# A graph layer's edge stage: one of the 64 gathers in each block, issued row by row from SyncE

## Chip, cores and metric

The kernel runs on one core of one Trainium2 chip. The metric is the device time of one execution in microseconds (us), the median over several executions. TensorE is PE (its weight loads PEld), VectorE is DVE, ScalarE is ACT, GpSimd is POOL and SyncE is SP. A letter q behind an engine (SPq) marks its instruction queue: register operations, waits and DMA issues.

## What is computed

The inputs are 6,250 nodes of 256 features, 206,250 edges of 128 features, and for each edge a source and a destination; the edges come sorted by destination.

```
def reference(x, src, dst, edge_attr_128, W_node, b_node, W_edge, b_edge, W_out, b_out):
    h = relu(layernorm(x))
    node_t = h @ W_node + b_node
    edge_t = edge_attr_128 @ W_edge + b_edge
    messages = node_t[src] * edge_t
    aggregated = segment_sum(messages, dst, num_segments=6250)
    return x + (aggregated @ W_out + b_out)
```

## The kernel before, in words

**Node stage.** A first stage of some 73 us normalises x, multiplies it by W_node and stores the result to HBM as `node_table` (line 244; the last piece line 258). SP issues these stores and all loads of this stage.

**Edge stage.** Edges are cut into tiles of 128. Eight tiles make one edge load (`load_edges`, line 266: 128 x 1024 float32, 512 KB, from `edge` into one of the two slots of `e_sb`). Two edge loads make a turn of 16 tiles (8 pairs of tiles), and four turns make a block of 64 tiles. There are NBLK = 25 blocks and one turn more. For each pair of tiles:

- ACT puts the bias into a bank of `ps_E` (line 401), and PE adds edge_attr @ W_edge to it (`edge_product`, line 816);
- the 256-float rows node_table[src] of each tile are fetched into `gathered` by one indirect DMA per tile, issued by POOL (line 329, `gather`), one row per partition at the indices in `src_stage`;
- DVE multiplies the two into `msg` (`multiply`, line 608), and builds the one-hot matrix `sel` (line 585);
- PE sums msg by destination with `sel` (`sum_pair`, line 830) into `ps_A`, which DVE adds into `aggT` (`flush`, line 617).

**What orders it.** Every engine has its own hand-written order, and they meet in semaphores. PE's products run two pairs ahead of its sums. POOL issues a group of four gathers once `msg_ready` tells that the buffers' former rows are used. SP issues edge load g once PE has used up load g-2 (the wait on `edge_mm` in line 268). In blocks 2 to 24 SP also loads two tiles of x for the output (`x_res`, line 278) after the first two edge loads. The last two tiles of each block (62 and 63) don't need POOL in the edge stage: POOL fetched their rows of x during the node stage (line 316, `raw`), and each block computes their node rows on PE. So POOL issues 62 gathers in a block: four turns of 16, less two.

**What the change touches on SP.** Before, SP has in a block eight edge loads and one x load, each with the register operations of its address (lines 268, 269, 277, 278), and the loop's own instructions in line 281, from block 2 on. Line 287 reads one flag from SBUF into a register (TENSOR_LOAD) after the loop. DVE does such a read for each flush, at line 612.

## Time and profile before

| | |
|---|---|
| median of 3 runs | 2053.44 us (2052.55 to 2056.73) |
| the profiled execution, its own time | 2053.22 us |
| its span, first to last instruction | 2051.4 us |
| busy: PE / PEld / POOL / DVE / ACT | 85% / 75% / 75% / 46% / 28% |
| mean granted TensorE clock | 0.939 of full speed |
| mean DMA traffic | 169 GB/s |
| the chain that ended last | POOL 25%, issue 23%, DMA 20%, PE 19%, DVE 9% |

The span is some 1.8 us shorter than the execution's own time. Busy shares count instructions that the engine executes; the issuing of DMAs, register operations and waits don't count, so SP has no busy share at all and must be read from its queue's rows. A busy PE isn't a PE at its peak, since matmuls are pipelined. In the chain, "issue" is time in which the engine waited for nothing that the profile shows, here mostly the pause between two of POOL's indirect DMAs.

### The profile page before, as it was taken

The numbers are of one execution on the slowest core, as the hardware profiler recorded it, in microseconds if no ns is written. First come the engines' busy times: TensorE is split into PE (matmuls) and PEld (weight loads), VectorE is DVE, ScalarE is ACT, GpSimd is POOL, SyncE is SP. The second block draws the span as 40 slices with busy tenths as digits, with TensorE's granted clock in tenths as the row PEclk, the third lists the DMA queues.
The fourth block names the chain that finished last, engine by engine and source line by source line (L and its number), as shares of the span: only waits on it lengthen the run. The fifth ranks groups of instructions, "written<-read, shape, count | busy, mean of one in ns | idle before, by whom it ended". The sixth has DMA issues, their size and how long they took to land.

```text
span 2051.4 us, 35845 instructions
## 1 busy us (share of the span) xinstructions
PE 1734.8 (85%) x10471; PEld 1535.5 (75%) x10471; DVE 948.1 (46%) x2107; ACT 583.5 (28%) x1027; POOL 1535.4 (75%) x1622
## 2 busy tenths in 40 slices
PE   8879889888898887898888898798788898788887
PEld 6668778777787777787777787787677787677776
DVE  6455444444444444444444444444444454444443
ACT  6522222222222222222222222232222222222221
POOL 7677777777777777777777777777777777777774
PEclk9989999999999899999999999999999999999998
DMA  8745555555555555545555555555555555545553
GB/s 299 254 141 168 170 157 167 167 166 167 166 164 169 167 159 174 165 157 177 156 167 175 160 166 167 165 167 167 165 166 167 167 163 171 166 156 177 163 160 114
DMA packets 127777, 347.53 MB, mean 169 GB/s; under 512 B 30770, under 2 KB 45340, under 8 KB 127644
## 3 DMA queue, kind: packets, MB, share of 16 engines
q0 software_dynamic: 77376, 211.39, 35.0%
q1 hardware_dynamic: 44012, 128.92, 18.1%
q10 hardware_dynamic: 6256, 6.03, 0.9%
q14 instruction: 120, 0.98, 0.1%
q8 instruction: 13, 0.21, 0.0%
HBM read 333.39 MB, written 12.82 MB: 169 GB/s over the span
## 4 chain that ended last, share of the span: by engine, by line
POOL 25%; issue 23%; DMA 20%; PE 19%; DVE 9%; DVEq 5%; POOLq 0%; ACT 0%; SPq 0%; ACTq 0%
POOL gathered L329 25%; DMA gathered<-node_table,src_stage 19%; PE ps_A L830 10%; PE ps_E L816 7%; DVE msg L608 6%; DVEq L612 3%; DMA x_ring<-in_x 1%; PE ps_E L790 1%; DVE aggT L617 1%; DVEq L617 0%; DVEq L607 0%; DVE stat L488 0%; PE ps_E L780 0%; PE ps_B L857 0%; PE ps_B L839 0%
## 5 line engine op out<-in xcount | busy, mean ns | idle before, releaser
L329 POOL DMA_INDIRECT gathered<-node_table,src_stage x1562 | 1484.5, 950 | 481.5 <-issue 416.1
L830 PEld LDWEIGHTS ps_A<-sel,msg 128*128 128x128 f32 x6448 | 877.0, 202 | 422.4 <-issue 246.9
L830 PE MATMUL ps_A<-sel,msg 128*128 128x80 f32 x6448 | 886.6, 283 | 299.3 <-DVE msg L608 298.4
L816 PE MATMUL ps_E<-we_sb,e_sb 128*128 128x256 f32 x3224 | 899.8, 404 | 0.0
L401 ACT COPY ps_E<-bias 128x512 f32<-128x512 f32 x802 | 472.9, 590 | 1417.3 <-DVE msg L608 1414.8
L608 DVE TENSOR_TENSOR msg<-ps_E,gathered 128x512 f32<-128x512 f32 x781 | 536.2, 687 | 622.1 <-DMA gathered<-node_table,src_stage 579.8
L816 PEld LDWEIGHTS ps_E<-we_sb,e_sb 128*128 128x128 f32 x3224 | 582.3, 200 | 51.4 <-issue 0.5
L585 DVE TENSOR_TENSOR sel<-ps_I,rel 128x320 f32<-128x320 f32 x403 | 194.3, 482 | 132.5 <-issue 128.9
L617 DVE TENSOR_TENSOR aggT<-aggT,ps_A 128x160 f32 x403 | 129.7, 322 | 271.0 <-PE ps_A L830 193.7
L857 PE MATMUL ps_B<-wn_sb,hT_sb 128*128 128x256 f32 x200 | 63.6, 475 | 0.0
L316 POOL DMA_INDIRECT raw<-in_x,src_early x50 | 47.4, 948 | 15.1 <-issue 15.1
L857 PEld LDWEIGHTS ps_B<-wn_sb,hT_sb 128*128 128x128 f32 x200 | 45.9, 241 | 7.4
L839 PE MATMUL ps_B<-wo_sb,aT_sb 128*128 128x256 f32 x192 | 48.2, 396 | 1.7 <-ACT aT_sb L477 1.7
L790 PE MATMUL ps_E<-wn_sb,hT_sb 128*128 128x256 f32 x196 | 48.9, 394 | 0.0
L839 PEld LDWEIGHTS ps_B<-wo_sb,aT_sb 128*128 128x128 f32 x192 | 35.7, 196 | 6.0 <-ACT aT_sb L477 1.9
L790 PEld LDWEIGHTS ps_E<-wn_sb,hT_sb 128*128 128x128 f32 x196 | 36.5, 196 | 4.8
L621 DVE COPY src_stage<-src_all 128x16 int32 (+1 forms) x100 | 18.7, 187 | 31.3 <-ACT aT_sb L423 31.3
L370 ACT ACTIVATE gathered<-x_ring,nmr,rstd 128x256 f32<-128x256 f32 x49 | 26.5, 589 | 12.6 <-DVE nmr L502 12.6
L412 ACT ACTIVATE x_ring<-raw,raw_shift,raw_scale 128x256 f32 (+1 forms) x50 | 27.2, 591 | 0.0
L780 PE MATMUL ps_E<-ident,gathered 128*128 128x128 f32 x98 | 16.6, 296 | 10.3 <-ACT gathered L370 10.0
L511 DVE TENSOR_TENSOR msg<-ps_E,bias 128x512 f32<-128x512 f32 (+1 forms) x25 | 16.7, 668 | 17.5 <-PE ps_E L790 17.5
L780 PEld LDWEIGHTS ps_E<-ident,gathered 128*128 128x128 f32 x98 | 12.3, 150 | 16.0 <-issue 9.6
(67 smaller groups left out, 248.5 us busy)
## 6 DMA issues: line engine op xcount, KB each, us to landing
e_sb<-in_edge SPq DMA_DIRECT2D x202, 512.0 KB, 3.9
gathered<-node_table,src_stage POOLq DMA_INDIRECT x1562
x_ring<-in_x SPq DMA_DIRECT2D x12, 512.0 KB, 6.3
node_table<-msg SPq DMA_DIRECT2D x24, 256.0 KB, 4.9
x_ring<-in_x SPq DMA_DIRECT2D x23, 256.0 KB, 5.5
out<-out_sb ACTq DMA_DIRECT2D x23, 256.0 KB, 4.6
raw<-in_x,src_early POOLq DMA_INDIRECT x50
src_all<-in_src SPq DMA_DIRECT2D x1, 704.0 KB, 6.2
```

The lines of the kernel that those rows point to most:

```text
L316: pool.indirect_dma_start(out=raw[:, r, :], out_offset=None, in_=x, in_offset=bass.IndirectOffsetOnAxis(ap=src_early[:, r:r + 1], axis=0)) ...
L329: pool.indirect_dma_start(out=gathered[:, s, j, :], out_offset=None, in_=node_table, in_offset=bass.IndirectOffsetOnAxis(ap=src_stage[:, c ...
L401: nc.scalar.copy(ps_E[j % 4][0:TE], bias2[0:TE, 1, :, :]).then_inc(seeded, 1)
L585: nc.vector.tensor_tensor(sel[:, u % 2, :, :], ps_I[:, 0:WIN].unsqueeze(1).to_broadcast([P, 4, WIN]), rel[:, bass.ds(16 * i + 4 * u, 4)].u ...
L608: nc.vector.tensor_tensor(msg[:, q, :, :], ps_E[q][:], rows, ALU.mult).then_inc(msg_ready, 1)
L612: at = dve.value_load(base_all[0:1, bass.ds(4 * i + u, 1)], min_val=0, max_val=N - 1)
L617: nc.vector.tensor_tensor(aggT[:, :, bass.ds(at, WIN)], aggT[:, :, bass.ds(at, WIN)], ps_A[u % 2][:, :, 0:WIN], ALU.add).then_inc(flushed, 1)
L790: last = nc.tensor.matmul(ps_E[v % 2][:, t, :], hT_sb[:, v % 2, 2 * t + h, :], wn_sb[:, h, :], start=(h == 0), stop=(h == H - 1))
L816: last = nc.tensor.matmul(ps_E[j % 4][0:TE, t, :], e_sb[:, (j // 4) % 2, c * TE:(c + 1) * TE], we_sb[:], start=False, stop=True, skip_grou ...
L830: last = nc.tensor.matmul(ps_A[u % 2][:, h, 0:WIN], msg[0:TE, j % 4, t, h * P:(h + 1) * P], sel[0:TE, u % 2, 2 * r + t, :], start=(r == 0 ...
L839: last = nc.tensor.matmul(sums[:, t * D:(t + 1) * D], turned(h, t), wo_sb[:, h, :], start=(h == 0), stop=(h == H - 1))
L857: last = nc.tensor.matmul(ps_B[:, t * D:(t + 1) * D], hT_sb[:, 0, 2 * t + h, :], wn_sb[:, h, :], start=(h == 0), stop=(h == H - 1))
```

## The change

Tile 61 of each of the blocks 1 to 24 is no longer gathered by POOL. SP fetches its 128 rows into a buffer of its own, `hand` (two slots), one plain DMA of one row (256 floats, 1 KB) each. The row numbers come from HBM in the form of one line of 128 per block, `src_hand`, into one partition (`hand_idx`), and from there eight at a time into SP's registers. SP issues the rows of block b+1 during block b, 16 after each edge load. POOL now issues 61 gathers in each of these blocks. In DVE's product of the pair with tile 61 the one operation of 512 columns becomes two of 256, with a wait for the 128 rows between them. The scratch `far_sel`, which serves a branch that isn't taken with these inputs, moves into a free part of `x_ring`. The diff, cut to its core:

```
+        hand = sb("hand", [P, 2, D])
+        hand_idx = x_ring[0:1, 2, 2, :].bitcast(I32).rearrange("a (z p) -> a z p", z=2)
...
-            def edge_block(b, first=0):
-                for c in range(first, 4):
-                    load_edges(4 * b + c, 0)
-                    load_edges(4 * b + c, 1)
-                    if c == 0 and not (isinstance(b, int) and b < 2):
-                        sp.wait_ge(out_ready, b - 1)
-                        sp.dma_start(x_res, rows_of(x, 2 * b - 4, 2)).then_inc(x_res_loaded, 16)
-            edge_block(0, 1)
-            edge_block(1)
-            with sp.Fori(2, NBLK) as b:
-                edge_block(b)
+            def load_hand_indices(b, z):
+                sp.dma_start(hand_idx[:, z, :], src_hand[bass.ds(b, 1), :]).then_inc(hand_idx_loaded[z], 16)
+
+            def fetch_rows(z, first, rows=16):
+                for p in range(first, first + rows, 8):
+                    _, at = nc.values_load_multi_w_load_instructions(
+                        hand_idx[0:1, z, p:p + 8], engines=[nc.sync.engine], min_val=0, max_val=N - 1,
+                        skip_runtime_bounds_check_because="src holds row numbers of x")
+                    for k in range(8):
+                        sp.dma_start(hand[p + k:p + k + 1, z, :], node_table[bass.ds(at[k], 1), :]
+                                     ).then_inc(hand_landed[z], 16)
+
+            def edge_block(b, z, turns):
+                static = isinstance(b, int)
+                if not (static and b < 2):
+                    sp.wait_ge(msg_ready, 32 * b - 1)
+                sp.wait_ge(hand_idx_loaded[1 - z], 16 * turns)
+                if not (static and b in (0, NBLK - 1)):
+                    load_hand_indices(b + 2, z)
+                for c in range(4):
+                    for s in range(2):
+                        if not (static and b == 0 and c == 0):
+                            load_edges(4 * b + c, s)
+                        if (c, s) == (0, 1) and not (static and b < 2):
+                            sp.wait_ge(out_ready, b - 1)
+                            sp.dma_start(x_res, rows_of(x, 2 * b - 4, 2)).then_inc(x_res_loaded, 16)
+                        if not (static and b == NBLK - 1):
+                            fetch_rows(1 - z, 32 * c + 16 * s)
+            load_hand_indices(1, 1)
+            load_hand_indices(2, 0)
+            for z in range(4):
+                sp.wait_ge(node_stored[z], 16 * stores_in(z))
+            edge_block(0, 0, 1)
+            edge_block(1, 1, 1)
+            with sp.Fori(1, NBLK // 2) as p:
+                edge_block(2 * p, 0, p + 1)
+                edge_block(2 * p + 1, 1, p + 1)
+            edge_block(NBLK - 1, 0, NBLK // 2 + 1)
...
-                    gather(b, c, 1, 6 if c == 3 else 8)
+                    gather(b, c, 1, 8 if c < 3 else 6 if isinstance(b, int) and b == 0 else 5)
...
-                nc.vector.tensor_tensor(msg[:, q, :, :], ps_E[q][:], rows, ALU.mult).then_inc(msg_ready, 1)
+                if (c, u, r) == (3, 3, 0) and hand_turn:
+                    z, turns = hand_turn
+                    nc.vector.tensor_tensor(msg[:, q, 0, :], ps_E[q][:, 0, :], gathered[:, s, 2 * q, :], ALU.mult)
+                    dve.wait_ge(hand_landed[z], 16 * P * turns)
+                    nc.vector.tensor_tensor(msg[:, q, 1, :], ps_E[q][:, 1, :], hand[:, z, :], ALU.mult).then_inc(msg_ready, 1)
+                else:
+                    nc.vector.tensor_tensor(msg[:, q, :, :], ps_E[q][:], rows, ALU.mult).then_inc(msg_ready, 1)
```

On SP, in the loop over the blocks, an edge load stood beside the next one before (ISA is the address arithmetic; line 268 belongs to the wait):

```order
L268 ISA
L269 ISA
L269 DMA e_sb<-in_edge 128x1024
L268 ISA
L269 ISA
L269 DMA e_sb<-in_edge 128x1024
```

With the change the same place reads (lines of the changed kernel):

```order
L272 ISA
L273 ISA
L273 DMA e_sb<-in_edge 128x1024
L281 TENSOR_LOAD x_ring
L285 ISA
L285 DMA hand<-node_table 1x256
L285 ISA
L285 DMA hand<-node_table 1x256
```

Behind each edge load there now stand two groups of one TENSOR_LOAD and eight pairs of ISA and row DMA (two of these pairs are shown), and only then the next edge load: 16 TENSOR_LOADs and 128 row DMAs in a block.

On DVE, at the end of a block's last turn, the change has:

```order
L616 TENSOR_TENSOR sel<-ps_I,rel 128x320
L633 REGISTER_ALU
L640 REGISTER_ALU
L643 TENSOR_TENSOR msg<-ps_E,gathered 128x256
L645 TENSOR_TENSOR msg<-ps_E,hand 128x256
L651 ISA
L651 TENSOR_LOAD base_all
```

The two products of 256 columns stand where one of 512 stood.

## Rows read from the trace of the kernel before

**Rows 1.** Time line of POOL, 947 to 954 us (start, duration, idle before)

```profile
947.85 0.95 POOL L329 DMA_INDIRECT gathered<-node_table,src_stage  x1 [0.30 <-issue]
949.10 0.95 POOL L329 DMA_INDIRECT gathered<-node_table,src_stage  x1 [0.30 <-DVE msg L608]
950.35 0.94 POOL L329 DMA_INDIRECT gathered<-node_table,src_stage  x1 [0.30 <-issue]
```

**Rows 2.** Source line 281 on SP: durations ns min/median/max, first and last start us

```profile
L281 SPq FUSED_REGOPS  x23: 68/68/82, 213.5 to 1923.7; - x23
L281 SPq ALU_OP  x23: 37/37/37, 292.0 to 2000.9; - x23
L281 SPq COMPARE_BRANCH  x23: 40/45/53, 292.0 to 2000.9; - x23
```

**Rows 3.** Waits, whole span: us in total, times, longest

```profile
DVE msg L608 <- DMA gathered<-node_table,src_stage: 579.8, 274, 11.2
POOL gathered L329 <- issue: 416.1, 1366, 0.3
...
POOL gathered L329 <- DVE msg L608: 59.1, 194, 0.3
```

**Rows 4.** Windows of one block: PE, PEld, DVE, ACT, POOL busy, clock, DMA share, GB/s

```profile
1000.00:1077.74 77.74, 65.35 (x405) 57.78 (x404) 35.59 (x77) 21.18 (x37) 58.85 (x63) 0.96 0.54 165
```

**Rows 5.** SP's own waits

```profile
SPq L269 <- PE ps_E L816: 1806.6, 200, 19.7
```

**Rows 6.** Source lines 268 and 269 on SP

```profile
L268 SPq FUSED_REGOPS  x161: 52/55/66, 226.6 to 1993.1; - x161
...
L269 SPq DMA_DIRECT2D e_sb<-in_edge x200: 327/333/351, 88.4 to 2021.2; - x100
L269 SPq FUSED_REGOPS  x184: 37/43/53, 225.7 to 2000.3; - x184
L269 SPq MOVE e_sb<-in_edge x184: 29/29/38, 225.8 to 2000.4; - x184
```

**Rows 7.** Time line of SP, 70 to 100 us

```profile
70.11 0.32 SPq L258 DMA_DIRECT2D node_table<-msg  x1
70.47 0.45 SPq L259 DMA_DIRECT2D dst_i<-in_dst  x1
70.96 0.46 SPq L260 DMA_DIRECT2D src_all<-in_src  x1
71.46 1.08 SPq L233 DMA_DIRECT2D bias<-in_b_out  x2
72.59 0.58 SPq L262 DMA_DIRECT2D wo_sb<-in_w_out  x1
73.22 0.68 SPq L264 DMA_DIRECT2D x_ring<-in_x  x1
88.41 8.38 SPq L269 DMA_DIRECT2D e_sb<-in_edge  x2
```

**Rows 8.** Source line 299 (106 partitions) and line 258 (128 partitions) on SP

```profile
L299 SPq DMA_DIRECT2D out<-msg x1: 332/332/332, 2047.1 to 2047.1; - x1
...
L258 SPq DMA_DIRECT2D node_table<-msg x1: 320/320/320, 70.1 to 70.1; - x1
```

**Rows 9.** TENSOR_LOAD on SP, on ACT and on DVE (source lines 287, 464, 612)

```profile
L287 SPq TENSOR_LOAD <-far_flag x1: 737/737/737, 2021.6 to 2021.6; - x1
...
L464 ACTq TENSOR_LOAD <-redo_flag x1: 473/473/473, 2023.6 to 2023.6; - x1
...
L612 DVEq TENSOR_LOAD <-base_all x403: 299/305/550, 85.5 to 2036.3; - x135
```

**Rows 10.** Source line 278 on SP, and its ALU_OP of line 277

```profile
L278 SPq FUSED_REGOPS  x23: 75/79/79, 233.9 to 1943.8; - x23
L278 SPq MOVE x_ring<-in_x x23: 29/29/29, 234.0 to 1944.0; - x23
L278 SPq DMA_DIRECT2D x_ring<-in_x x23: 383/384/384, 234.1 to 1944.0; - x23
...
L277 SPq ALU_OP  x23: 37/37/48, 233.9 to 1943.8; - x23
```

**Rows 11.** DMA issues: KB each, median us to landing; and the queue of ACT's and SP's stores

```profile
q10 hardware_dynamic: 6256, 6.03, 0.9%
...
e_sb<-in_edge SPq DMA_DIRECT2D x202, 512.0 KB, 3.9
...
src_early<-in_src_raw SPq DMA_DIRECT2D x1, 25.0 KB, 1.8
```

More of the change, by code:

```diff
@@ L5, with gnn_program @@
 QUAD = 4 * TE
-def gnn_program(nc, x, src, src_raw, dst, base, edge, w_node, b_node, w_edge, b_edge, w_out, b_out, out):
+def gnn_program(nc, x, src, src_raw, src_hand, dst, base, edge, w_node, b_node, w_edge, b_edge, w_out, b_out, out):
     import concourse.bass as bass
@@ L181, in gnn_program @@
         raw_landed = sem("raw_landed")
+        hand_idx_loaded = [sem(f"hand_idx_loaded{z}") for z in range(2)]
+        hand_landed = [sem(f"hand_landed{z}") for z in range(2)]
         raw_stats = sem("raw_stats")
@@ L591, in landed, with multiply @@
                 if (s, h) == (1, 1):
-                    return 224 * b + (224 if c == 3 else 64 * c + 64)
+                    if isinstance(b, int) and b == 0:
+                        return 224 if c == 3 else 64 * c + 64
+                    return 208 * b + (224 if c == 3 else 64 * c + 80)
                 return 64 * (4 * b + c + 1)
-            def multiply(b, c, u, r):
+            def multiply(b, c, u, r, hand_turn):
                 i = 4 * b + c
@@ L659, in finish_block, with edge_block @@
                 add_x(out_ready)
-            def edge_block(b, turns=4, last_quad=3):
+            def edge_block(b, hand_turn=None, turns=4, last_quad=3):
                 done = not (isinstance(b, int) and b < 2)
@@ L667, in edge_block @@
                         for r in range(2):
-                            multiply(b, c, u, r)
+                            multiply(b, c, u, r, hand_turn)
                             if r == 0 and not (isinstance(i, int) and i == 0 and u == 0):
@@ L703, in _ @@
             dve.wait_ge(idx_loaded, 32)
-            edge_block(1)
-            edge_block(2)
-            with dve.Fori(3, NBLK) as b:
-                edge_block(b)
+            edge_block(1, (1, 1))
+            edge_block(2, (0, 1))
+            with dve.Fori(0, (NBLK - 3) // 2) as p:
+                edge_block(2 * p + 3, (1, p + 2))
+                edge_block(2 * p + 4, (0, p + 2))
             dve.wait_ge(flag_ready, 1)
@@ L710, in _ @@
             redo = dve.value_load(redo_flag[0:1, 0:1], min_val=0, max_val=N)
-            edge_block(NBLK, 1)
+            edge_block(NBLK, turns=1)
             flush(IT - 1, 2)
@@ L919, in _ @@
                         ).then_inc(last_mm, 1)
-_INS = ["x", "src", "src_raw", "dst", "base", "edge", "w_node", "b_node", "w_edge", "b_edge", "w_out", "b_out"]
+_INS = ["x", "src", "src_raw", "src_hand", "dst", "base", "edge", "w_node", "b_node", "w_edge", "b_edge", "w_out", "b_out"]
 def by_tile(rows, tiles, pad):
@@ L949 @@
     src_raw = src_cols.reshape(128, blocks + 1, 64)[:, :blocks, 62:64].reshape(128, 2 * blocks)
+    src_hand = np.zeros((blocks + 2, 128), src.dtype)
+    src_hand[:blocks] = src_cols.reshape(128, blocks + 1, 64)[:, :blocks, 61].T
     edge = np.zeros((tiles * TE, k), edge_attr.dtype)
@@ L952 @@
     edge = edge.reshape(tiles // TPG, TPG * TE, k).transpose(0, 2, 1)
-    values = (x_rows, src_cols, src_raw, by_tile(dst, tiles, -1), dst[::QUAD].reshape(1, quads), edge,
+    values = (x_rows, src_cols, src_raw, src_hand, by_tile(dst, tiles, -1), dst[::QUAD].reshape(1, quads), edge,
               L0_gnn_W_node, L0_gnn_b_node, L0_gnn_W_edge, L0_gnn_b_edge, L0_gnn_W_out, L0_gnn_b_out)
```

4 lines of the change are left out of this document (2 added, 2 removed).

## Prediction, made before the run

> **What bounds the kernel now.** I read the time line of POOL first. It issues indirect DMAs without a break, one each 1.25 us: 0.95 us for the instruction and 0.30 us of pause that nothing ends but the issue itself [rows 1]. 62 of them make 77.5 us. The loop rows on SP give the length of a block: 22 blocks lie between the first and the last start, (1923.7 - 213.5) / 22 = 77.74 us [rows 2]. So a block is POOL's 62 gathers and 0.24 us more. The waits agree: DVE's largest wait is for the gathered rows, 579.8 us, while POOL waits for DVE 59.1 us in all, and 416.1 us are its own issue pauses [rows 3]. The window of one block shows who would be next: PE is busy for 65.35 of 77.74 us, DVE for 35.59, and the DMA engines are at 0.54 [rows 4]. PE is thus the next bound of the engines that compute, 12 us away. SP does next to nothing: of the span it spends 1806.6 us waiting at its edge loads [rows 5]. But that says only that ten DMA issues a block are cheap. The change gives it 138.
>
> **The part removed.** One indirect DMA of 62: 1.25 us a block [rows 1], in 24 blocks 30 us. POOL's block becomes 77.74 - 1.25 = 76.49 us. That is all that the change can win, and only if SP needs less than that for its own block.
>
> **The part added on SP.** Its price per row is built from the same kind of instruction in the edge loads [rows 6]: address arithmetic 43 ns, a MOVE that stands before each DMA at a register address 29 ns, the DMA's issue 333 ns. Between neighbouring instructions lie some 40 ns (70.11 + 0.32 to 70.47, and 70.47 + 0.45 to 70.96) [rows 7], three times for a row: 43 + 29 + 333 + 120 = 525 ns. 128 rows: 67.2 us.
>
> Could the issue of one row be cheaper, having one partition in place of 128? The trace has no such DMA. The nearest is the last store, 106 partitions at 332 ns, beside 320 ns for 128 partitions [rows 8]: the issue doesn't get shorter with an odd, smaller shape. Upward, the issue with a further dimension costs 384 ns [rows 10], and issues that follow each other at once cost 0.45 us and more, where the issuer seems to be held by the transfer before it [rows 7]. The row loads have 0.19 us of register work between them and little to move, so I take 333 ns, and keep 0.32 to 0.45 us as bounds; below 0.32 us nothing in the trace speaks for it, but nothing excludes it.
>
> The 16 register reads of eight values: SP's only TENSOR_LOAD took 737 ns for one value, ACT's 473 ns, DVE's 305 ns in the median [rows 9]. I take SP's own, with a gap 0.777 us, and nothing more for seven further values of one contiguous piece: 16 x 0.777 = 12.4 us. Bounds: 0.345 us each (5.5 us), and above about 1.2 us each (19 us), if each further value costs some tens of ns. The Trainium skill, "DMA: Bandwidth & Descriptors", section "Latency and other measured facts", gives a floor of about 600 ns for such a load; an estimate by that figure would be 16 x 0.64 = 10.2 us, and the forecast below would be some 52 us lower. The one row of SP that this trace has lies above that figure, and the row decides.
>
> The rest of SP's block, as rows show it: eight edge loads of 525 + 55 + 40 ns = 0.62 us [rows 6], 5.0 us; the x load 37 + 79 + 29 + 384 + 4 x 40 = 0.69 us [rows 10]; the new load of 128 row numbers as an edge load, 0.6 us; the loop's three instructions once in two blocks, 0.1 us [rows 2].
>
> **The waits added.** At a block's start SP waits until DVE has used `hand` in the last pair but one of the block, tile 61, before it overwrites it. The last edge load of a block needs 3.9 us to land [rows 11]; then three pairs at PE's 65.35 / 32 = 2.04 us [rows 4] and one product, 0.7 us: 10.7 us after its issue. SP itself is through with its 16 rows 0.37 + 16 x 0.525 + 2 x 0.777 = 10.3 us after it. The wait is then 0.4 us. Queued behind it stand the next edge load and the rows; that makes it a part of SP's chain. DVE's wait for `hand_landed` costs nothing in either case: the rows of block b+1 are issued during block b, and tile 61 comes at the end of block b+1, some 70 us later. DVE's two half products cost a few tenths of a us more, once a block, under DVE's 42 us of idle time a block [rows 4].
>
> **The sum.** SP's block: 67.2 + 12.4 + 5.0 + 0.7 + 0.6 + 0.1 + 0.4 = 86.4 us, against 76.49 us of POOL. So SP becomes the bound. Edge loads are in the same queue, 16 rows behind each other, so each of them comes when SP gets there, 10.8 us after the one before, and PE, DVE and POOL are paced by it.
>
> Along the time line: SP ends its node stage at 73.9 us [rows 7]. With 1.8 us for the row numbers (the landing of the smallest load) [rows 11] the rows begin at 75.8 us. Blocks 0 and 1 have constant addresses for the edge loads (0.37 us each) and no x load: 67.2 + 12.4 + 6 x 0.37 = 81.8 us and, with eight loads and the row numbers, 83.0 us. Blocks 2 to 23: 22 x 86.4 = 1900.8 us. SP is then at 2141.4 us, and the last edge load of block 23 was issued at about 2130.7 us. Before, that load stood at about 1923.0 us, just ahead of the last loop start [rows 2], and the span ended 128.4 us later. With block 24 at POOL's 61 gathers that is 127.2 us: a span of 2257.9 us. The profiled execution took 1.8 us more than its span, and its 2053.22 us are the median of the runs but for 0.2 us. **Forecast: 2260 us**, 10% slower.
>
> The edges of this case: 10 ns on each row are 3072 x 0.01 = 31 us. A DMA issue of 384 ns makes it 2417 us, TENSOR_LOADs at ACT's price 2159 us, at DVE's 2094 us. So its own range is 2094 to 2417 us.
>
> **Rivals.**
>
> *1. SP is fast enough, POOL stays the bound: faster.* It decides at 128 r + 16 t = 76.49 - 6.4 = 70.1 us, r a row and t a register read with their gaps. With t = 0.777 a row must stay under 0.450 us, a DMA issue under 0.26 us; with t = 0.345 the issue may take 0.31 us. For it speaks that no one-partition DMA is in the trace, and that the MOVE and the gaps may be partly hidden when such instructions come in long series. Against it: of the issues shown, of four shapes, none is under 320 ns in the median [rows 6 to 8, 10]. Its price is 24 x 1.25 = 30 us: 2023 us. PE's 65.35 us a block would not stop it. Chance 0.20.
>
> *2. The issue is dearer in series.* At the 0.45 us of an issue right behind another [rows 7] a row costs 0.642 us, 3072 x 0.117 = 359 us more: about 2620 us. For it: issues right behind each other do cost more here. Against it: the loads behind which that was seen move 128 to 700 KB, a row 1 KB. Chance 0.07.
>
> *3. The rows pile up on one DMA engine.* If the rows land one after another, each needing the 1.8 us of the smallest load seen [rows 11], 128 of them take 230 us a block, and with it the edge loads behind them in the same queue: 24 x (230 + 19 - 77.7) = 4110 us more, some 6200 us. The point from which this decides is a row's own time above 0.525 us. Against it: the store queue's packets, of 1 KB in the main, take 0.9% of 16 x 2051.4 us for 6256, 47 ns each [rows 11]; at that rate 128 rows are 6 us of one engine, beside a share of 0.54. Behind this stands a rule of the Trainium skill, same page, section "Why a DMA increments its semaphore by 16 and not by 1": the number of DMA engines that a copy uses divides its slowest dimension that isn't 1, and they are the lowest-numbered ones. No row here can show on which engine a packet ran. Chance 0.03.
>
> *4. No change.* SP's block would have to fall within 0.2 us of 77.74 us. Chance 0.02.
>
> **How the numbers follow.** The likeliest case has 0.68, and gives the 2260 us. The range leaves out rivals 2 and 3 and the tip of the main case, and takes in rival 1: 2020 to 2420 us. A measurement of this kernel tells a difference of about 0.2% (4 us) from none. Faster by more: 0.20; within: 0.02; slower by more: 0.68 + 0.07 + 0.03 = 0.78.
>
> **What the profile after would show.** If I am right: the row DMAs on SP at 0.33 us in distances of 0.525 us without long gaps, TENSOR_LOADs at about 0.74 us, SP's waits at the edge loads nearly gone, pairs of loop turns 173 us apart, POOL's wait for DVE grown to some 10 us a block, DVE waiting for PE and PE's weight loads for edge data. Wrong is it if the rows' issue is at 0.26 us or less with POOL still at one gather each 1.25 us all through, or if the TENSOR_LOADs of eight values cost over 1.2 us.

## Result and profile after

The change makes the kernel **faster**: 2025.82 us in the median of four runs (2023.01 to 2028.15), beside 2053.74 us for the kernel before in the same rounds (2052.55 to 2056.73). The ratio is 0.9855 (95% interval 0.9842 to 0.9869), 1.45% less. The forecast was 2260 us; what happened is rival 1, priced at 2023 us. The profiled execution took 2023.01 us, its span is 2021.1 us, the mean granted clock 0.932 (0.939 before).

The page of the changed kernel, its first and fifth part (lines have moved: POOL's gather is L360 now, PE's products L856, DVE's product L647 and, for the pair with tile 61, L643 and L645):

```profile
PE 1728.7 (86%) x10471; PEld 1564.2 (77%) x10471; DVE 936.4 (46%) x2131; ACT 584.7 (29%) x1027; POOL 1510.4 (75%) x1598
...
L360 POOL DMA_INDIRECT gathered<-node_table,src_stage x1538 | 1459.5, 949 | 477.6 <-issue 419.1
```

POOL has 24 gathers less than the 1562 of before, and each still takes 949 ns. Its time line has kept its pace, one gather each 1.25 us with nothing but the issue between them (start, duration, idle before), as in [rows 1]:

```profile
1001.03 0.94 POOL L360 DMA_INDIRECT gathered<-node_table,src_stage  x1 [0.30 <-issue]
1002.28 0.94 POOL L360 DMA_INDIRECT gathered<-node_table,src_stage  x1 [0.30 <-issue]
```

What SP pays for a row and for a register read, and its edge loads (source lines 285, 281 and 273: ns min/median/max, first and last start); the last row is the end of SP's loop of two blocks:

```profile
L285 SPq FUSED_REGOPS  x3072: 37/37/51, 81.8 to 1913.0; - x192
L285 SPq MOVE hand<-node_table x3072: 29/29/37, 81.9 to 1913.1; - x192
L285 SPq DMA_DIRECT2D hand<-node_table x3072: 224/228/569, 82.0 to 1913.1; - x192
...
L281 SPq TENSOR_LOAD <-x_ring x384: 707/778/1401, 81.0 to 1908.9; - x192
...
L273 SPq DMA_DIRECT2D e_sb<-in_edge x200: 327/362/689, 98.1 to 1992.4; - x100
...
L310 SPq ALU_OP  x11: 41/41/41, 384.4 to 1913.4; - x11
```

A row's DMA is issued in 228 ns, where I had taken 333 ns. From the first to the last of eleven loop ends lie 20 blocks: (1913.4 - 384.4) / 20 = 76.45 us a block, where POOL's 61 gathers at 1.25 us make 76.25 us. Before it was 77.74 us [rows 2].

SP's time line through one block's end and the next one's start (start, duration; register work isn't shown, so a gap is register work, a read or a wait):

```profile
1064.79 0.36 SPq L273 DMA_DIRECT2D e_sb<-in_edge  x1
1066.07 7.29 SPq L285 DMA_DIRECT2D hand<-node_table  x16
1076.02 0.23 SPq L277 DMA_DIRECT2D x_ring<-in_src_hand  x1
1076.55 0.36 SPq L273 DMA_DIRECT2D e_sb<-in_edge  x1
```

Where no x load and no such wait lies between, an edge load mostly comes 8.9 to 9.4 us after the one before. At this block's end SP is through with its rows at 1073.36 and stands for 2.66 us, all but some 0.4 us of it the wait for DVE's use of `hand`. The waits, over the whole span (us in total, times, longest):

```profile
DVE msg L647 <- DMA gathered<-node_table,src_stage: 237.9, 113, 10.9
PE ps_E L856 <- DMA e_sb<-in_edge: 217.7, 101, 6.1
...
DVE msg L647 <- PE ps_E L856: 144.6, 70, 6.7
...
POOL gathered L360 <- DVE msg L647: 50.4, 156, 2.5
```

and SP's own:

```profile
SPq L273 <- PE ps_E L856: 73.7, 12, 12.3
...
SPq L277 <- DVE msg L645: 23.0, 11, 4.3
```

Two things have turned over on the way. SP's 1806.6 us of waiting at the edge loads [rows 5] have become 73.7 us: SP is at work nearly all the time and its edge loads are late, so PE now waits 217.7 us for edge data, in 101 places, about every second load. And DVE, which used to wait 579.8 us for gathered rows [rows 3], waits only 237.9 us for them and 144.6 us for PE (33.4 us before). Yet POOL's wait for DVE is no longer than before (50.4 against 59.1 us [rows 3]), so all this lateness fits under POOL's 76.25 us. The window of one block (columns as in [rows 4]):

```profile
1000.00:1076.20 76.20, 65.20 (x406) 59.43 (x405) 34.92 (x78) 21.20 (x38) 57.61 (x62) 0.93 0.56 169
```

The chain of work that ended last shows the same closeness. SP's queue, of which it held 0% before, is now its largest part, and POOL has fallen from 25% to 11%:

```profile
SPq 29%; PE 23%; issue 19%; DMA 13%; POOL 11%; DVE 3%; DVEq 1%; ACT 0%; POOLq 0%; ACTq 0%
```

Read alone, this line would say that SP has become the bound. Two chains of nearly equal length look like that as well, and only a run without the rows can tell the two cases apart (experiment 2).

### The profile page after: what moved, and what is told of

The parts are those of the page before. It is cut to its first block, busy times and chain, and to the rows that moved or that the text cites. A ratio compares the mean times of both kernels' runs of the same rounds, so it can differ in the third digit from the quotient of the medians.

```text
span 2021.1 us, 45477 instructions
## 1 busy us (share of the span) xinstructions
PE 1728.7 (86%) x10471; PEld 1564.2 (77%) x10471; DVE 936.4 (46%) x2131; ACT 584.7 (29%) x1027; POOL 1510.4 (75%) x1598
## 4 chain that ended last, share of the span: by engine, by line
SPq 29%; PE 23%; issue 19%; DMA 13%; POOL 11%; DVE 3%; DVEq 1%; ACT 0%; POOLq 0%; ACTq 0%
SPq L285 19%; POOL gathered L360 11%; PE ps_E L856 10%; PE ps_A L870 9%; DMA e_sb<-in_edge 7%; SPq L281 6%; DMA gathered<-node_table,src_stage 4%; SPq L273 2%; DVE msg L647 1%; PE ps_B L897 1%; DMA x_ring<-in_x 1%; PE ps_E L830 1%; DVEq L651 1%; SPq L301 0%; DMA x_ring<-in_src_hand 0%
## 5 line engine op out<-in xcount | busy, mean ns | idle before, releaser
L360 POOL DMA_INDIRECT gathered<-node_table,src_stage x1538 | 1459.5, 949 | 477.6 <-issue 419.1
L856 PE MATMUL ps_E<-we_sb,e_sb 128*128 128x256 f32 x3224 | 926.1, 412 | 230.7 <-DMA e_sb<-in_edge 217.7
L870 PEld LDWEIGHTS ps_A<-sel,msg 128*128 128x128 f32 x6448 | 895.9, 202 | 112.3 <-issue 52.1
L870 PE MATMUL ps_A<-sel,msg 128*128 128x80 f32 x6448 | 871.8, 281 | 42.8 <-DVE msg L647 40.5
L856 PEld LDWEIGHTS ps_E<-we_sb,e_sb 128*128 128x128 f32 x3224 | 587.9, 202 | 303.6 <-issue 193.5
L647 DVE TENSOR_TENSOR msg<-ps_E,gathered 128x512 f32<-128x512 f32 x757 | 518.0, 684 | 386.4 <-DMA gathered<-node_table,src_stage 237.9
L897 PE MATMUL ps_B<-wn_sb,hT_sb 128*128 128x256 f32 x200 | 52.9, 411 | 0.0
L897 PEld LDWEIGHTS ps_B<-wn_sb,hT_sb 128*128 128x128 f32 x200 | 39.9, 211 | 5.0
L879 PEld LDWEIGHTS ps_B<-wo_sb,aT_sb 128*128 128x128 f32 x192 | 35.7, 196 | 6.2 <-ACT aT_sb L508 2.1
L660 DVE COPY src_stage<-src_all 128x16 int32 (+1 forms) x100 | 19.2, 192 | 30.6 <-ACT aT_sb L454 30.6
```

Of the source, the lines that this page charges most:

```text
L360: pool.indirect_dma_start(out=gathered[:, s, j, :], out_offset=None, in_=node_table, in_offset=bass.IndirectOffsetOnAxis(ap=src_stage[:, c ...
L647: nc.vector.tensor_tensor(msg[:, q, :, :], ps_E[q][:], rows, ALU.mult).then_inc(msg_ready, 1)
L856: last = nc.tensor.matmul(ps_E[j % 4][0:TE, t, :], e_sb[:, (j // 4) % 2, c * TE:(c + 1) * TE], we_sb[:], start=False, stop=True, skip_grou ...
L870: last = nc.tensor.matmul(ps_A[u % 2][:, h, 0:WIN], msg[0:TE, j % 4, t, h * P:(h + 1) * P], sel[0:TE, u % 2, 2 * r + t, :], start=(r == 0 ...
L879: last = nc.tensor.matmul(sums[:, t * D:(t + 1) * D], turned(h, t), wo_sb[:, h, :], start=(h == 0), stop=(h == H - 1))
L897: last = nc.tensor.matmul(ps_B[:, t * D:(t + 1) * D], hT_sb[:, 0, 2 * t + h, :], wn_sb[:, h, :], start=(h == 0), stop=(h == H - 1))
```

## The experiments

Three readings of the result were to be told apart. POOL's gathers alone set the time, and the rows are free, with room to spare; or the rows cost something, and the gather saved is worth more than shows; or the rows are free, but SP is just short of being the bound. A separate question was what the price of a row's issue hangs on. The experiments ran on several chips, so each is told by its ratio to the kernel before on its own chip.

### 1. The rows without the gather saved

```
-                    gather(b, c, 1, 8 if c < 3 else 6 if isinstance(b, int) and b == 0 else 5)
+                    gather(b, c, 1, 6 if c == 3 else 8)
...
-                    nc.vector.tensor_tensor(msg[:, q, 0, :], ps_E[q][:, 0, :], gathered[:, s, 2 * q, :], ALU.mult)
                     dve.wait_ge(hand_landed[z], 16 * P * turns)
-                    nc.vector.tensor_tensor(msg[:, q, 1, :], ps_E[q][:, 1, :], hand[:, z, :], ALU.mult).then_inc(msg_ready, 1)
+                    nc.vector.tensor_tensor(msg[:, q, :, :], ps_E[q][:], rows, ALU.mult).then_inc(msg_ready, 1)
```

> SP fetches the 128 rows a block as in the change, but POOL gathers all 62 tiles and DVE uses POOL's. Theory (POOL's count of gathers sets the block, SP has a few us to spare): no change against the kernel before, 2053 us within 4 us, POOL at one gather each 1.25 us. Rival (the rows and the late edge loads cost something of their own that the saved gather more than pays for): 2060 us or more, and then the gather saved would be worth over 30 us.

Measured: 2057.33 against 2056.89 us, ratio 0.9999 (0.9990 to 1.0009). The loop ends on SP:

```profile
L310 SPq ALU_OP  x11: 41/41/41, 384.2 to 1937.3; - x11
```

(1937.3 - 384.2) / 20 = 77.66 us a block, as before. 3072 row DMAs, 384 register reads and the late edge loads cost nothing that can be measured while POOL has 62 gathers.

### 2. The gather saved without the rows

```
+            nc.vector.memset(hand[:], 0.0)
...
-                        if not (static and b == NBLK - 1):
-                            fetch_rows(1 - z, 32 * c + 16 * s)
...
-                    dve.wait_ge(hand_landed[z], 16 * P * turns)
```

> POOL gathers 61 tiles, nobody fetches the rows of tile 61 (its messages are multiplied by zeros), and SP does what it did before. Theory (POOL sets the block): 2053 - 30 = 2023 us, the same as the change within 4 us. Rival (SP's rows hold the change back): under 2018 us here.

Measured: 2027.56 against 2056.89 us, ratio 0.9862 (0.9844 to 0.9880), which is the change's own 0.9855 within the intervals. DVE's product is split in two here as well. The loop ends of this kernel are line 299, and SP idles at its edge loads again:

```profile
L299 SPq ALU_OP  x11: 37/37/37, 366.7 to 1895.0; - x11
```

```profile
SPq L273 <- PE ps_E L845: 1785.3, 200, 17.8
```

(1895.0 - 366.7) / 20 = 76.42 us a block, against 76.45 us with the rows. So the gain is POOL's alone, and the rows are free here too: the reading by which they cost something falls by these two runs.

### 3. and 4. More rows on SP: where is the edge?

Rows fetched a second time into a free buffer, in groups of eight with one register read each: three groups a block (24 rows), or one.

```
+SLOTS = (1, 4, 6)
+MORE = 3
...
+                            if 2 * c + s in SLOTS:
+                                fetch_more(1 - z, 16 * c + 8 * s)
```

> The change with 24 further rows a block fetched by SP into a scratch buffer, three groups of one register read and eight rows. At 0.41 us a row and 0.83 us a read SP's block grows by 12.4 us, from some 73.5 to 86 us. Theory (a bound of SP paces everything, as the prediction had it with a block of 86.4 us; only the row's price was wrong): 24 x 10.3 = 247 us more than the change, 2260 to 2280 us. Rival (SP's lateness is absorbed by buffers, or costs more than its own time because edge loads come in bursts): under 2200 or over 2320 us.

Measured: 2326.62 us in two runs, ratio 1.1308 (1.1285 to 1.1330). Its loop ends and two of its waits:

```profile
L323 SPq ALU_OP  x11: 41/41/41, 427.7 to 2222.7; - x11
```

```profile
PE ps_E L869 <- DMA e_sb<-in_edge: 446.4, 118, 10.2
...
POOL gathered L373 <- DVE msg L660: 362.5, 214, 5.9
```

A block is (2222.7 - 427.7) / 20 = 89.75 us: SP is the bound, and POOL now waits 362.5 us for DVE. The time is about 50 us above what I had expected. I had held the wait at the block's start to be slack that more rows would use up. But the groups stand in the 2nd, 5th and 7th of the block's eight rounds, and the wait stands behind the last edge load, in the eighth: what is put ahead of it doesn't shorten it. It has even grown, from 23.0 to 32.0 us in 11 times; why wasn't tested. The granted clock was lower, 0.88 in the window from 1000 to 1090 us, and PE was busy for 70.78 us of these 90 us, so PE isn't the bound here either.

With one group (`SLOTS = (4,)`, `MORE = 1`), expected with that in mind:

> The change with 8 further rows a block (one read, eight rows: 4.1 us of SP). This asks how near SP is to being the bound. The traces of the change and of the run with 24 further rows show SP at work for 74 and 86.3 us of a block, and waiting at the block's start for some 2.2 and 3 us. Theory D (that wait is part of SP's chain and doesn't shrink, so SP's block with 16 rows behind each edge load is already 76.2 us, level with POOL's 76.25): 78.2 + 2.8 = 81 us a block, 2130 to 2145 us. Rival E (the wait is slack that POOL leaves SP, and shrinks to the 0.4 us of the prediction): 78.6 us a block, 2075 to 2090 us. Theory F (SP has more slack than both): 2040 us or less.

Measured: 2102.17 against 2052.23 us, ratio 1.0249 (1.0224 to 1.0273), between what the two theories gave. The loop ends and SP's wait:

```profile
L323 SPq ALU_OP  x11: 41/41/41, 392.4 to 1996.3; - x11
```

```profile
SPq L280 <- DVE msg L658: 21.0, 11, 2.5
```

(1996.3 - 392.4) / 20 = 80.2 us a block. SP is the bound here. Eight rows and a read are 8 x 0.411 + 0.82 = 4.1 us; without them SP's own block would take 76.1 us. POOL's takes 76.25 us by its gathers, and 76.42 us in experiment 2. **The third reading holds**: the change stands on the edge, and eight rows more turn a gain of 1.5% into a loss of 2.5%. The wait has neither grown nor given way (21.0 us in 11 beside 23.0 us in 11).

### 5. Taking time off SP

Sixteen row numbers a read, and the wait for `hand` moved behind the block's first edge load:

```
-                for p in range(first, first + rows, 8):
+                for p in range(first, first + rows, 16):
...
-                if not (static and b < 2):
-                    sp.wait_ge(msg_ready, 32 * b - 1)
...
+                        if (c, s) == (0, 0):
+                            if not (static and b < 2):
+                                sp.wait_ge(msg_ready, 32 * b - 1)
```

> The change with SP's work eased in two ways: 16 row numbers a read in place of 8 (a read of 16 cost 1.0 to 1.2 us beside 0.75 us for 8, so some 3 us less a block), and the wait for the used-up buffer moved behind the first edge load of the block. POOL still issues 61 gathers. Theory (POOL's count sets the block, SP is at most level with it): the same as the change within 4 us. Rival (SP is already the bound of the change in part of the blocks): 2015 us or less.

Measured: 2021.87 against 2052.23 us, ratio 0.9854 (0.9838 to 0.9871), the change's own 0.9855. SP's wait has grown to 72.8 us in 11, that is 6.6 us a time. A round of SP now takes 8.5 to 8.8 us in place of 8.9 to 9.2 us in the main, PE waits 137.4 us for edge data in place of 217.7 us, and the time is unchanged. The change stands on the edge, but on POOL's side of it.

### 6. What the issue of a row costs, and why

In block 24, where SP fetches nothing for a next block, single loads of 1 to 128 partitions at register addresses, each once the one before has landed:

```
+STEPS = [[(1, 1), (2, 2)], [(4, 4), (8, 8)], [(16, 16), (17, 1)], [(32, 2), (64, 4)],
+         [(106, 8), (128, 16)], [(1, 1), (16, 8)], [(17, 16), (128, 8)], [(1, 8)]]
...
+                sp.dma_start(hand[0:rows, 1, :], node_table[bass.ds(at[0] if isinstance(at, (tuple, list)) else at, rows), :]
+                             ).then_inc(step_landed, 16)
```

> In the last full block, where SP idles, 15 further DMAs at register addresses with 1, 2, 4, 8, 16, 17, 32, 64, 106 and 128 partitions of 1 KB, each behind a register read of 1, 2, 4, 8 or 16 values. Theory A (the issue costs by the number of DMA engines that share the copy, one for 1 and 17 partitions, 16 for 16 and 128): about 0.23 us at 1 and at 17 partitions, two for 2 and 106, 0.33 us at 16, 32, 64 and 128, in between for 4 and 8. Rival B (by the number of rows): it rises from 1 to 128, with 17 dearer than 16, and 106 near 128. Rival C (a single row is a case of its own): 0.23 us at 1 alone, 0.33 us at all others. The reads: flat at 0.72 to 0.80 us up to 8 values; if each value costs, 16 values are over 0.85 us.

Measured (2027.09 us, one run), four of the issues in order of time, of 1, 16, 17 and 106 partitions:

```profile
L299 SPq DMA_DIRECT2D hand<-node_table x1: 273/273/273, 1920.8 to 1920.8; - x1
...
L299 SPq DMA_DIRECT2D hand<-node_table x1: 321/321/321, 1935.0 to 1935.0; - x1
...
L299 SPq DMA_DIRECT2D hand<-node_table x1: 266/266/266, 1938.0 to 1938.0; - x1
...
L299 SPq DMA_DIRECT2D hand<-node_table x1: 274/274/274, 1948.5 to 1948.5; - x1
```

17 partitions cost what 1 does, 106 what 2 do (272 ns); 16 cost more, and 128 still more (356 ns). It isn't the size that counts. Single issues scatter, though (64 partitions took 592 ns, which I can't explain), so the same was done in series of six, without address arithmetic between them:

```
+SERIES = [(1, 1), (17, 2), (2, 4), (4, 16), (8, 1), (16, 2), (21, 4), (1, 16)]
```

> In the last full block, eight series of six DMAs at register addresses, each DMA with 1, 17, 2, 4, 8, 16, 21 or again 1 partitions of 1 KB, without waits inside a series. The single issues of the first ladder took 0.27 to 0.28 us at 1, 2, 17 and 106 partitions, 0.31 us at 4, 0.33 us at 8 and 16, 0.35 us at 128. Rival B (by the rows it has to cut into descriptors): 17 and 21 are dearer than 16. Reads of 1, 2, 4 and 16 values twice: about 0.3 us for 1, growing with the count to over 1.0 us at 16.

Measured (2024.28 us, one run): time line of SP, one row for each series of six (start, duration of all six):

```profile
1920.78 1.90 SPq L299 DMA_DIRECT2D hand<-node_table  x6
1926.01 1.94 SPq L299 DMA_DIRECT2D hand<-node_table  x6
1933.66 1.92 SPq L299 DMA_DIRECT2D hand<-node_table  x6
1941.34 2.03 SPq L299 DMA_DIRECT2D hand<-node_table  x6
1947.65 2.16 SPq L299 DMA_DIRECT2D hand<-node_table  x6
1955.79 2.63 SPq L299 DMA_DIRECT2D hand<-node_table  x6
1964.71 2.23 SPq L299 DMA_DIRECT2D hand<-node_table  x6
1975.73 1.85 SPq L299 DMA_DIRECT2D hand<-node_table  x6
```

| partitions | 1 | 17 | 2 | 4 | 8 | 16 | 21 | 1 |
|---|---|---|---|---|---|---|---|---|
| median issue, ns | 228 | 232 | 237 | 256 | 277 | 369 | 277 | 225 |

The first issue of each series took 32 to 60 ns more than the rest, which fits the 273 ns of the single one. At 16 partitions it is the other way: the first took 321 ns, as the single one did, and the rest 365 to 370 ns. The price rises with the largest divisor of the partition count that is at most 16: 1, 1, 2, 4, 8, 16, 7. 17 costs as 1; 21 costs as 8, since its divisor is 7. (The expectation had put 21 beside 1, which was a slip of mine in applying the rule.) Behind this stands a rule of the Trainium skill, "DMA: Bandwidth & Descriptors", section "Why a DMA increments its semaphore by 16 and not by 1": the number of DMA engines that share a copy is the largest one up to 16 that divides its slowest dimension that isn't 1.

The DMA packets bear this number out. The changed kernel, the single issues and the series of six have in all:

```profile
DMA packets 132890, 348.14 MB, mean 172 GB/s; under 512 B 33483, under 2 KB 51150, under 8 KB 132686
DMA packets 133548, 348.69 MB, mean 172 GB/s; under 512 B 33600, under 2 KB 51808, under 8 KB 133344
DMA packets 133551, 348.58 MB, mean 172 GB/s; under 512 B 33723, under 2 KB 51810, under 8 KB 133346
```

The series add 660 packets under 2 KB. 420 of them are their rows of 1 KB, 6 x (1 + 17 + 2 + 4 + 8 + 16 + 21 + 1), and the other 240 are under 512 B: exactly 6 x (1 + 1 + 2 + 4 + 8 + 16 + 7 + 1), the divisors. The 15 single issues add 117 under 512 B, the sum of their divisors too. So a DMA leaves one small packet for each part into which it is split, and a single row isn't split, although the rule, read by the letter, would look at its 256 columns. The price follows this number and not the number of data packets: 17 partitions leave 17 of them and cost 232 ns, 16 leave 16 and cost 369 ns. No row names the DMA engine of a packet. And the number isn't all: single issues of 16, 32 and 128 partitions, all in 16 parts, took 321 and 331, 316, and 356 and 352 ns.

### 7. What a register read costs

Reads of 1 to 16 row numbers on SP, at several offsets, twice each, again in block 24:

```
+            def read_8_from_5():
+                return read(hand_idx[0:1, 1, 5:13], **why)
```

> In the last full block SP reads 1, 2, 3, 4, 5, 6, 7, 8, 12 and 16 row numbers from SBUF into registers, and 4, 5 and 8 from an offset of 5 numbers, 4 from an offset of 4, 2 from an offset of 2; each twice, each followed by one row DMA. In the runs so far a read of 4 from an aligned offset took 0.50 us on ACT, a read of 5 from offsets in steps of 5 took 1.31 us. Theory A (the values are fetched in pieces of 4 numbers or less, and a count that isn't a multiple of 4 falls apart into single numbers): 1 about 0.3 us, 4 about 0.3 to 0.5, 8 0.5 to 0.75, 16 about 1.0 to 1.2, and 5, 6 and 7 dearer than 8. Rival B (only the offset counts): 5, 6 and 7 from offset 0 lie between 4 and 8, and 4 and 8 from offset 5 are dear. The whole kernel's time stays that of the change, 2025 us.

Measured (2024.28 us, one run), the reads of 4, 5, 7, 8 and 16 values from the first one on, of 4 from the sixth, and of 8 from the sixth:

```profile
L302 SPq TENSOR_LOAD <-x_ring x2: 543/554/565, 1921.9 to 1949.3; - x2
...
L305 SPq TENSOR_LOAD <-x_ring x2: 763/782/802, 1922.9 to 1950.3; - x2
...
L311 SPq TENSOR_LOAD <-x_ring x2: 1159/1165/1171, 1931.2 to 1955.5; - x2
...
L314 SPq TENSOR_LOAD <-x_ring x2: 767/771/775, 1932.8 to 1957.1; - x2
...
L320 SPq TENSOR_LOAD <-x_ring x2: 1201/1202/1202, 1935.5 to 1959.8; - x2
...
L323 SPq TENSOR_LOAD <-x_ring x2: 1067/1074/1082, 1937.5 to 1964.2; - x2
...
L335 SPq TENSOR_LOAD <-x_ring x2: 1892/1894/1897, 1943.0 to 1969.7; - x2
```

Eight values cost less than seven. The medians of two reads each fit within 0.06 us an estimate of 0.32 us, 0.22 us for each full group of four that begins at a multiple of four, and 0.19 us for each value outside one: 8 values 0.76, 7 values 1.11, 16 values 1.20. A piece that begins elsewhere seems to have no such groups at all (8 from the sixth: 0.32 + 8 x 0.19 = 1.84). The same count also scatters from place to place, mostly by some 0.2 us: in the two runs of experiment 6 four values took 0.31 to 0.51 us, eight 0.52 to 0.75 us and one 0.28 to 0.48 us, and here one value took 0.48 and 0.96 us. The 0.39 us between seven and eight is more than that. The change's reads of eight from a multiple of eight are thus at the cheap end.

### 8. How much another gather would bring

Tile 60 taken from POOL as well, and nobody fetches anything:

```
+                    gather(b, c, 1, 8 if c < 3 else 6 if isinstance(b, int) and b == 0 else 4)
...
+                    nc.vector.tensor_tensor(msg[:, q, 0, :], ps_E[q][:, 0, :], hand[:, 1 - z, :], ALU.mult)
```

> POOL gathers 60 tiles, nobody fetches the rows of tiles 60 and 61 (their messages are multiplied by zeros), SP and ACT do what they did before the change. It is the most that a second tile could bring. Theory: 24 x 2 x 1.25 = 60 us under the kernel before, 1997 us. Rival (PE with its 65 us a block or the landing of the gathers begins to bind): 2005 us or more.

Measured: 1992.46 against 2052.23 us, ratio 0.9706 (0.9689 to 0.9722), 2.9% for two gathers. The first gave 1.4% in experiment 2, so the second gives as much: PE isn't the bound yet.

### 9. Tile 60 by ACT

SP has no room for it; ACT is busy for 29%. Beside SP as eased in experiment 5, ACT issues five rows behind each of its first 26 bias writes of a block.

```
+            def fetch_some(z, step):
+                first, rows = 5 * step, min(5, P - 5 * step)
...
+                    for k in range(rows):
+                        act.dma_start(hand2[first + k:first + k + 1, z, :], node_table[bass.ds(at[k], 1), :]
+                                      ).then_inc(hand2_landed[z], 16)
```

> The eased kernel with tile 60 too taken from POOL: its 128 rows are fetched by ACT's queue, five after each seed of a pair of banks. POOL issues 60 gathers: 75.0 us a block. Theory (POOL's count sets the block as long as the queues that fetch rows stay under it; ACT waits for 1357 us of the span): another 30 us less, 1995 to 2000 us. Rival (ACT's seeds come late behind five row issues and a read, 2.4 us in each pair's 2.34 us): no gain or a loss, 2030 us or more, with PE waiting for ACT. Second rival (SP's block of some 73 us and its wait is the bound before POOL's 75.0): 2005 to 2020 us.

Measured: 2602.87 against 2052.23 us, ratio 1.2675 (1.2648 to 1.2702). ACT's reads and rows, and who waits:

```profile
L467 ACTq TENSOR_LOAD <-x_ring x624: 715/1307/1641, 83.2 to 2511.3; - x156
```

```profile
PEld ps_E L878 <- ACT ps_E L435: 418.2, 288, 5.5
...
PE ps_E L878 <- ACT ps_E L435: 373.1, 273, 5.0
```

In the kernels before and after, ACT writes a bias only when DVE frees the bank, and PE needs it soon. Here 1.31 us of read and five rows stand between two bias writes, some 3.4 us in all, where a pair has 76.25 / 32 = 2.4 us. PE waits for ACT in nearly 300 places. The five of a read are also the dear kind: most of these reads begin at no multiple of four, and their values count singly (1.31 us, as five from the sixth took on SP in experiment 7, where five from the first took 0.78 us). Four cost ACT 0.50 us in the next run.

### 10. A version that beats both

Two repairs. Steps of four rows on ACT, aligned (128 = 32 x 4, one step a bias write). And no address arithmetic: DVE multiplies the row numbers by 1024 once a block, so the registers hold byte offsets.

```
+        table_bytes = node_table.rearrange("a d -> (a d)").bitcast(U8)
...
+                        sp.dma_start(hand[p + k:p + k + 1, z, :].bitcast(U8), table_bytes[bass.ds(at[k], 4 * D)].rearrange("(a n) -> a n", a=1)
...
+                first, rows = 4 * step, 4
...
+                    nc.vector.tensor_scalar(hand_idx[:, z, a:a + P], hand_idx[:, z, a:a + P], float(4 * D), None, ALU.mult
+                                            ).then_inc(hand_scaled, 1)
```

> Tiles 60 and 61 of a block from ACT's and SP's queues again, POOL at 60 gathers, with the address arithmetic taken out of the queues: DVE multiplies the row numbers by the row's 1024 bytes once a block, and a row is then a MOVE and a DMA, 0.32 us in place of 0.41. ACT issues four rows behind each seed (1.3 us and a read of 4 values, 0.3 to 0.5 us) where five rows and a read of 5 took some 2.9 us and made the block 101 us. Theory (ACT's step must stay under a pair's 2.34 us, then POOL's 60 gathers set the block): 1992 to 2000 us, as with two gathers less and nobody fetching. Rival (ACT's seeds stay on PE's path, since each now waits for up to 1.8 us of issues): 2030 us or more, with PE waiting for ACT.

Measured: 2007.44 against 2051.78 us, ratio **0.9782 (0.9765 to 0.9798)**: 2.2% faster than the kernel before, and its interval lies wholly under the change's.

```profile
L479 ACTq DMA_DIRECT2D x_ring<-node_table x3072: 223/235/562, 86.4 to 1911.9; - x192
...
L475 ACTq TENSOR_LOAD <-x_ring x768: 477/502/715, 85.8 to 1910.0; - x192
...
L321 SPq ALU_OP  x11: 41/41/41, 369.7 to 1893.1; - x11
```

```profile
PEld ps_E L897 <- ACT ps_E L443: 104.7, 98, 6.0
...
DVE src_stage L690 <- ACT aT_sb L465: 161.6, 23, 8.8
```

On SP sixteen rows behind one read of sixteen numbers take 5.1 us in most rounds, (5.1 - 0.23) / 15 = 0.325 us each, against 0.411 us with the arithmetic. But a block takes (1893.1 - 369.7) / 20 = 76.17 us where 60 gathers need 75.0 us, and the ratio lies 0.0076 above that of experiment 8, some 16 us: not all of the second gather's worth arrives. SP isn't the reason: it waits 281.5 us at its edge loads. PE's weight loads wait 104.7 us for ACT's bias writes, and DVE waits 161.6 us for ACT's part of the output stage (30.6 us with the change). That these waits are the 16 us is read from the trace and wasn't tested by a run of its own.

### 11. Shifting rows from ACT to SP

ACT 96 of tile 60's rows, SP the other 32 beside its 128:

```
+                            first = 96 + 8 * c + 4 * s
...
+                            for k in range(4):
+                                sp.dma_start(hand2[first + k:first + k + 1, 1 - z, :].bitcast(U8),
...
-                first, rows = 4 * step, 4
+                first, rows = 3 * step, 3
```

> As the run before, but of tile 60 ACT fetches 96 rows, three behind each seed, and SP the other 32, four behind each edge load with a read of their own. ACT's step is some 0.35 us shorter; SP has 160 rows of 0.32 us and 24 reads, some 70 us a block, under POOL's 75.0. If ACT's step is what binds the run before, this one is faster by up to 24 x 32 x 0.35 = 270 us at most and lies at 1992 to 2010 us; if POOL binds both, they are alike within 4 us; if SP binds, this one is slower than the run before.

Measured: 2061.11 against 2051.78 us, ratio 1.0044 (1.0027 to 1.0060); a block takes (1955.7 - 389.0) / 20 = 78.3 us. SP stands for only 90.8 us at its edge loads (281.5 us in experiment 10): eight more reads and 32 more rows have used up its room, and most of its rounds take 9.0 us and more. PE waits 86.5 us for edge data (35.7 us in experiment 10). ACT's steps are shorter, yet PE and its weight loads wait 213 us for ACT in all, more than the 178 us of experiment 10. SP as the one bound is thus likely and not proven. One tile for each of the two queues, as in experiment 10, stays the best that was tried.

## Why the prediction was wrong

**The bound of the kernel before**: right. POOL's pace of 1.25 us was the time, and a gather less is worth 1.25 us a block: predicted 30 us, measured 1.4% (29 us) in experiment 2.

**The row on SP, the step that failed**: "so I take 333 ns". The issue took 228 ns. With address arithmetic 37 ns (43 predicted) and MOVE 29 ns (29), a row comes each 0.411 us (in one round, six rows without a read between them take 2.29 us: (2.29 - 0.23) / 5 = 0.412). 128 rows are 52.6 us, not 67.2 us, and those 14.6 us decided the case. The reasoning behind the 333 ns was from the shape: 106 partitions cost 332 ns [rows 8], 128 cost 320, "the issue doesn't get shorter with an odd, smaller shape". Experiment 6 shows that partitions are the wrong measure, and that 106 and 128 don't say what 1 will. (The row of 106 was a store at 332 ns; a load of 106 partitions took 274 ns. Whether store or load makes that difference wasn't tried.) The rule that would have hinted at it was in the prediction, as a support of rival 3: the number of engines that share a copy. I asked of it only where the rows land and not what an issue for one engine costs against one for sixteen.

**The register reads**: right in size, 16 x 0.777 us predicted, 778 ns in the median measured and some 0.82 us with the gaps. But for a wrong reason: "nothing more for seven further values" isn't so. One value costs 0.28 to 0.96 us by where and when it is read, and eight are cheap because they are two full groups.

**The wait at the block's start**: predicted 0.4 us, measured about 2.2 us (2.66 us less 0.4 us; some blocks have 1 us more or less). Its own working was sound: the latency from the last edge load to DVE's use of `hand` was put at 10.7 us, and SP goes on 11.2 us after that load (1064.79 to 1076.02). SP was only through with its rows earlier. Cheaper rows in the last round are therefore worth nothing to SP: of 128 rows, 16 and two reads lie under this latency. The gain of 14.6 us comes to 12.8 us at SP.

**The sum**, with the measured terms: rows 52.6, reads 13.1, edge loads 8 x 0.67 = 5.4, x load 0.7, row numbers 0.5, loop 0.1, wait 2.2: 74.6 us. The rounds themselves are longer than these medians add up to, 9.1 us in the mean in place of 0.67 + 16 x 0.411 + 2 x 0.82 = 8.89 us, in part because the first row behind a read is issued in 0.26 to 0.28 us. Eight of these differences, 1.5 us, make it 76.1 us, as does experiment 4 taken backwards, against POOL's 76.25 us. Against the forecast's 86.4 us this is a whole change of regime, from SP to POOL. The mechanism of the forecast, that SP paces everything once its block is the longer one, was right, as experiment 3 shows. Had the row cost 0.525 us, SP's block would have been some 89 us (76.1 + 14.6 - 1.8), close to the 89.75 us of experiment 3 and its 2327 us: the 2260 us would still have been 2 to 3% low.

**Rival 1** was right in its price (2023 us; 2025.82 measured) and in its point of decision: "a row must stay under 0.450 us". With the wait's true behaviour the point lies lower, at 112 r + 14 t + 11.2 + 0.5 + 7 x 0.67 + 0.7 + 0.1 = 76.25, that is r near 0.42 us with t = 0.82, and lower still, a few ns above 0.411, if the 76.1 us of experiment 4 are taken for r = 0.411. The row came in at 0.411: that it stayed below was a matter of some 0.3 us a block. Its chance of 0.20 was too low: no row of the trace bore on one-partition issues, and "nothing excludes it" was written of the very value that came; a bound that is drawn from rows of another kind shouldn't have held two thirds of the chance.

**Rival 2** (dearer in series) fell: issues in series are cheaper by 32 to 60 ns than the first one. Only at 16 partitions are they dearer, by 48 ns. **Rival 3** (pile-up on one DMA engine): the packets of experiment 6 say that a row indeed isn't split, but the rows do not hold each other up enough to matter; DVE's wait for `hand_landed` isn't among the waits, and the series at 0.411 us run evenly.

**The signs listed for the profile after**: SP's waits at the edge loads gone, yes (1806.6 to 73.7 us); PE waiting for edge data, yes (217.7 us at the products, 10.1 us at the weight loads that were named); DVE waiting for PE, yes (144.6 us); a pair of turns 173 us apart, no (152.9 us); POOL's wait for DVE up to 10 us a block, no (2.1 us). So the mechanism by which SP paces the loads was there, just inside the slack. Of the two signs for "wrong" the first came, an issue under 0.26 us with POOL at 1.25 us all through; the second, reads of over 1.2 us, didn't (0.778 us in the median).

Left open: ACT's first row DMA behind each read took 467 ns in the median in experiment 10 and the following ones 234 ns; the 592 ns of the single load of 64 partitions; and the price of a store against a load.

## What to carry to other kernels

A queue that isn't busy can take work off a bound engine for nothing, but only up to that engine's own block time, and here the margin was some 0.3 us in 76 (76.1 against 76.42 us): before such a step, reckon the queue's whole block, and afterwards ask how far it stands from the edge, because eight more rows of 1 KB turned a gain into a loss. Don't carry the issue price of a wide DMA over to a one-row DMA; price it by a row of its own kind, or keep the case open in the chances. Work behind a late wait is worth nothing when it gets shorter: count what lies under the latency apart from what lies ahead of it.

## What the runs showed of the hardware that I hadn't expected

- **The issue of a DMA on SP** costs 228, 237, 256, 277, 369 ns in series for 1, 2, 4, 8, 16 partitions, and 17 partitions cost as 1. 32 to 60 ns come on top for the first after a pause, save at 16 partitions, where the first is the cheaper one (321 ns). The price goes with the number of parts into which the DMA is split, which shows in its small packets.
- **One row at a register address** takes SP 0.411 us, 228 ns of it the issue, 66 ns register instructions and the rest gaps; with byte offsets in the registers about 0.32 us.
- **Register reads** go by aligned groups of four, each value give or take some 0.2 us by place: 0.55 us for four, 0.77 us for eight, 1.20 us for sixteen, but 1.17 us for seven and 1.89 us for eight that begin at the sixth. The Trainium skill, "DMA: Bandwidth & Descriptors", section "Latency and other measured facts", gives a floor of about 600 ns for such a load. The 0.55 us of four values, and ACT's 0.50 us in experiment 10, lie under it, as DVE's 0.305 us did before [rows 9]: here the measurement decides, and it isn't a floor.
- **The mean granted clock was lower where PE waited more for edge data**: 0.951 in experiment 2, where edge data is early, 0.932 with the change, where PE waits 2.2 us before about every second load, 0.906 and 0.861 with 8 and 24 more rows. It isn't the only thing that goes with it: before the change edge data is early too, and the mean is 0.939. In the windows of one block PE's busy time didn't rise from 0.96 to 0.93 (65.35 to 65.20 us), so with the change this costs nothing; at 0.88, with 24 more rows, it was 70.78 us.
